# Chebyshev layer of a fused graph kernel: VectorE makes a row's low part ahead of the next attention scores

## The edit

In the loop over the rows of the first hop, `low(p, 1, ib)` stands at the head of the body and no longer behind the scores. It now also stands ahead of `plain_low` (a part of the matrix's low half, first pair only) in rows 0 to 2, and ahead of `attended` (the end of a batch's attention: division and residual) in row 3.

```diff
                 for ib in range(NB):
+                    low(p, 1, ib)
                     if p == 0 and ib < 3:
                         plain_low(ib + 2)
                     if more and ib == 3:
                         attended(S * p + S)
                     if more:
                         for t in HOP_TILES.get(ib + 1, ()):
                             scores(base + t)
-                    low(p, 1, ib)
                     if p == 0 and 3 <= ib < NB - 2:
                         plain_low(ib + 2)
                     if more and ib == 4:
```

## What the kernel has to compute

```python
# attention
h = jnp.einsum('bnf,fo->bno', x, w)
e = leaky_relu(e_src[:, :, None] + e_dst[:, None, :], 0.2)
e = jnp.where((a > 0)[None], e, -jnp.inf)
out = jnp.einsum('bij,bjo->bio', softmax(e, axis=-1), h)
...
# Chebyshev, A1 and A2 are both adj
x1 = jnp.einsum('bnf,nw->bwf', x0, A)
x2 = 2.0 * jnp.einsum('bnf,nw->bwf', x1, A) - x0
out = relu(concat([X, x1, x2, x1, x2]) @ Theta1 + bias)
```

## Baseline

| | |
|---|---|
| median of 3 runs | 879.97 us |
| the profiled execution | 881.21 us, its span 879.4 us |
| TensorE (PE) busy | 849.2 us, 97% |
| VectorE (DVE) busy | 568.8 us, 65% |
| ScalarE (ACT) busy | 294.1 us, 33% |
| scores: L1327, L1330, 64 times each | 81.5 and 78.7 us |
| exponentials, L1023, 64 times | 73.4 us |
| low part, L1381, 64 times | 26.1 us busy; 58.4 us idle ahead of it, 58.0 of them for ACT L1063 |
| attention matmuls, L689 | idle ahead of them 3.7 us, 3.5 for ACT L1023 |
| chain of work that ended last | PE 71%, DVE 20%, ACT 5% of the span |

### One profiled run, no edit

One profiled execution on the slowest core, in us unless ns is written; L12 is line 12 of the kernel. 1 busy time (PEld: TensorE's weight loads), 2 busy tenths in 40 slices (PEclk: granted clock), 3 DMA queues, 4 the chain that ended last, 5 costly groups with the idle time before them and its releaser, 6 DMA issues.

```text
span 879.4 us, 14913 instructions
## 1 busy us (share of the span) xinstructions
PE 849.2 (97%) x6107; PEld 795.7 (90%) x6107; DVE 568.8 (65%) x1382; ACT 294.1 (33%) x596; POOL 168.5 (19%) x218
## 2 busy tenths in 40 slices
PE   7999999998999959999999999999999999999996
PEld 6999999988888858999999999999998889888885
DVE  4576679997897777967695769561434233425545
ACT  5152534363251524444444444442114223210000
POOL 4143516131142500213021302120110000002222
PEclk9999999999999979999999999999999999999998
DMA  8433223133745361020102000000870000391023
GB/s 279 117 133 154 104 104 113 59 122 116 246 139 195 114 175 65 8 73 1 49 25 73 1 1 1 1 1 1 209 175 1 1 1 1 92 252 40 20 77 95
DMA packets 73555, 75.50 MB, mean 86 GB/s; under 512 B 3376, under 2 KB 63856, under 8 KB 72464
## 3 DMA queue, kind: packets, MB, share of 16 engines
q1 hardware_dynamic: 65984, 51.22, 19.8%
q0 software_dynamic: 6784, 23.21, 7.4%
q10 hardware_dynamic: 720, 0.13, 0.1%
HBM read 50.34 MB, written 24.22 MB: 85 GB/s over the span
## 4 chain that ended last, share of the span: by engine, by line
PE 71%; DVE 20%; ACT 5%; issue 2%; DMA 2%; SPq 0%; POOL 0%; POOLq 0%; DVEq 0%; ACTq 0%
PE ring L739 14%; PE ring L763 10%; PE ring L800 9%; PE att L689 8%; PE ring L638 8%; PE ring L703 6%; DVE r_plain L1327 5%; DVE r_plain L1330 5%; DVE unwanted_plain L1308 3%; PE ring L709 3%; PE ring L599 2%; PE ring L775 2%; PE ring L786 2%; ACT r_plain L1023 1%; PE ring L647 1%
## 5 line engine op out<-in xcount | busy, mean ns | idle before, releaser
L739 PE MATMUL ring<-r,at_hi 128*128 128x256 f32 x1024 | 193.0, 289 | 0.0
L739 PEld LDWEIGHTS ring<-r,at_hi 128*128 128x128 f32 x1024 | 159.9, 193 | 0.0
L739 PE MATMUL ring<-r,at_lo 128*128 128x256 f32 x512 | 145.4, 284 | 0.0
L689 PE MATMUL att<-h_ext_plain,r_plain 128*128 128x129 f32 x1024 | 125.0, 279 | 3.7 <-ACT r_plain L1023 3.5
L689 PEld LDWEIGHTS att<-h_ext_plain,r_plain 128*128 128x128 f32 x1024 | 120.1, 194 | 6.7 <-ACT r_plain L1023 6.0
L1023 ACT ACTIVATE r_plain<-r_plain,e_d 128x1024 f32<-128x1024 f32 x64 | 73.4, 1149 | 109.7 <-DVE r_plain L1330 109.7
L739 PEld LDWEIGHTS ring<-r,at_lo 128*128 128x128 f32 x512 | 98.4, 192 | 0.0
L638 PE MATMUL ring<-r,at_hi 128*128 128x256 f32 x512 | 94.4, 286 | 0.3
L1308 DVE CUSTOM_DVE_ANT_0 unwanted_plain<-r_plain 128x1024 bf16<-128x1024 bf16 x64 | 84.5, 1320 | 1.3
L1619 POOL TENSOR_TENSOR neg_m<-mv,minus_t 128x8 f32<-128x8 f32 x24 | 13.4, 557 | 374.8 <-DVE mv L1357 188.9
L763 PE MATMUL ring<-at_hi,r 128*128 128x512 f32 x256 | 82.2, 395 | 0.4
(11 more groups left out here) (150 smaller groups left out, 1454.2 us busy)
## 6 DMA issues: line engine op xcount, KB each, us to landing
r_plain<-shift_row SPq DMA_DIRECT2D x8, 1024.0 KB, 4.8
square_kept<-r POOLq DMA_DIRECT2D x32, 256.0 KB, 3.2
r_plain<-in_adj_dram SPq DMA_DIRECT2D x8, 512.0 KB, 6.9
transposed_kept<-at_hi POOLq DMA_DIRECT2D x8, 512.0 KB, 4.4
transposed_kept<-at_lo POOLq DMA_DIRECT2D x8, 512.0 KB, 5.0
r_plain<-dst_row SPq DMA_DIRECT2D x8, 512.0 KB, 4.5
r_plain<-in_adj_dram POOLq DMA_DIRECT2D x8, 512.0 KB, 4.6
at_hi<-transposed_kept SPq DMA_DIRECT2D x8, 512.0 KB, 5.8
```

What stands on the lines that cost most here:

```text
L689: last = nc.tensor.matmul(att[:, k0, k * (D + 1):(k + 1) * (D + 1)], pt(g)[:, (b0 + k) * P:(b0 + k + 1) * P], h_ext[:, b % S, jb, :], star ...
L739: nc.tensor.matmul(ring[:, b, 0:S * D], a[:, jb, ib * P:(ib + 1) * P], z(hop, lo)[:, jb, :], start=(jb == 0 and n == 0), stop=False)
```

## Forecast, written ahead of the run

TensorE was taken to bound the kernel, with VectorE's scores ending last in places in the first hop. Losses of 6.2 + 4.4 + 4.4 = 15.0 us for pairs 0 to 2 on 880 gave 895 us, between 888 and 899.

## Measured

Slower: a run takes 2.0% more time than it did.

The changed kernel took 897.76 us (median of 4 runs, 897.03 to 898.27) against 880.44 us for the kernel before: 1.0201 times as long, 95% interval 1.0185 to 1.0218. That is 17.3 us more. (One run of the kernel before took 2986.24 us; it counts in the median of its four, not in the ratio.)

A forecast was written before the change was run, and what follows sets the result against it.

The forecast's parts named there:

- No work removed, and the earlier low part worth nothing: Whole kernel: the change adds and removes no work, and nobody needs the low part before the second hop.
- Row 3 as the place of the loss: First hop, pair 1: `attended` begins 4.1 us later, the two tiles and TensorE behind them move by 4.0.
- Pair 0, 6.2 us: VectorE also makes the matrix's low half there: some 4.7 us through row 3, 1.5 more in rows 4 to 6.
- Pairs 1 and 2, 4.4 us each: First hop: 4.0 us from row 3 and 0.4 from rows 4 to 6 in pair 1, as much in pair 2.
- The 0.4 us for rows 4 to 6 in pairs 1 and 2: VectorE's waits there, with scores at 2.45 us each, still just fit and add some 0.4 us.
- the forecast 1.5 us: Rows 4 to 6: VectorE idles about 1.5 us per row, as ScalarE takes the high part behind the second exponential.
- within 2%: Whole kernel: time within 2% of the kernel before, chance 0.75.
- slower by more: Whole kernel: slower by over 2%, chance 0.23.
- The way to no loss: TensorE's work between the rows covers VectorE's later start, the second hop begins as now, time stays at 880 us.

## Review

### Why the prediction came out as it did

The main cause: in the fourth row (row 3) of the first hop of pairs 0 to 2, VectorE, which works strictly in order, now waits 3.1 to 4.7 us for the high part of that row (ScalarE's copy of the row's result, from which VectorE subtracts the low part) before it finishes the previous batch's attention and makes the scores of the two attention tiles that TensorE takes behind row 4. TensorE, which had 0.25 to 0.34 us of waiting there, runs dry for 3.74 us each time and then works for a while at half its clock. With that one low part put back behind the scores the kernel took 884.5 us against 897.8; with that one alone moved to the front of the kernel before it took 896.3 against 880.3.

- **No work removed, and the earlier low part worth nothing: right.** The second hop doesn't start earlier for it; the busy time of VectorE is 569.8 us against 568.8, and what follows pair 2 took 293.6 us in both kernels.
- **Row 3 as the place of the loss, 4.1 us for VectorE and 4.0 for TensorE: right, in both to 0.1 us.** Measured from the start of pair 1, the division that closes the attention began 4.1 us later, and the tiles behind row 4 began 3.9 us later (37.71 against 33.81 us). With the low part between that division and the scores, so that only the scores waited, TensorE's wait was 1.33 us in place of 3.74 and the kernel took 889.4 us.
- **Pair 0, 6.2 us: right in sum, 6.3 measured.** It has VectorE nearly full, as predicted: with row 3 alone moved it lost 3.6 us, with all rows but row 3 moved 2.8. The 32 matmuls behind its wait were slow as well (5.61 us), and the forecast had nothing for that, but here it cost nothing: with the wait filled by repeated matmuls and the clock at 1.00, pair 0 took 101.94 us against 101.95. VectorE's scores end last there, so leaving the clock out did no harm in this pair.
- **Pairs 1 and 2, 4.4 us each: too small; this is the term that was mis-sized.** They lost 6.0 and 4.9 us, of which 3.9 are the later start and 2.1 and 1.0 the slower matmuls behind it. The sum took the matmuls behind the wait at the speed of the kernel before, though a wait of nearly that length was itself forecast. The 32 matmuls behind it took 6.40 and 5.28 us, against 3.74 for 32 that followed without a wait, and 4.25 for the same ones in the kernel before, its 0.25 us of waiting included. The granted clock was 0.50 from 453 to 459 us in pair 1 and 0.55 from 549 to 552 us in pair 2. With TensorE running row 4's matmuls twice, so that its wait shrank to 0.86 us, the clock stayed at 1.00 and pairs 1 and 2 were 1.5 and 0.3 us shorter, in spite of the added work. The kernel before already had such a stretch, at the start of its pair 0 (a row of TensorE's timeline, then a window: busy time by engine, granted clock, DMA share, GB/s):

```profile
315.89 1.19 PE L709 MATMUL ring<-w,r_plain 128*128 128x128 f32 x4 [4.97 <-DVE r L1381]
...
315.00:318.00 3.00, 2.11 (x10) 2.14 (x11) 2.68 (x4) 2.53 (x7) 0.00 (x0) 0.50 1.04 285
```

  Behind a wait of 4.97 us the granted clock was 0.50, and 4 matmuls took 1.19 us; 4 of the same shape took 0.61 at 444.88 us. The Trainium skill ("Perfetto Trace Analysis", section on matmul optimizations) says that the engine's power follows its use, so that matmuls should run back to back in batches. These rows show its clock doing so, and not its power.
- **The 0.4 us for rows 4 to 6 in pairs 1 and 2: didn't show in the changed kernel,** where TensorE was by then later than the scores; it does show (0.5 us in each pair) where row 3's low part stays behind the scores. VectorE idled the forecast 1.5 us in rows 4 and 6, and not at all in row 5. So the two parts hide each other in some measure: 16.1 and 4.2 us alone, 17.3 together.
- **The total: 895 us predicted, 897.8 measured,** inside the range of 888 to 899. Of the 2.8 us, 1.6 and 0.5 are what pairs 1 and 2 lost beyond 4.4 each, 0.1 is pair 0, and 0.4 is that the kernel before took 880.4 us and not 880. Nothing in the forecast set the upper end of 899 by a slower clock, so that the time still fell inside the range owes something to luck. The parts left out carry the ratio to 1.0201, and its interval lies on both sides of 1.02; within 2% had been called three times as likely as slower by more.
- **The way to no loss, TensorE covering VectorE's delay with its work between the rows: not so in row 3.** From the end of row 3 to the first tile behind row 4 it now takes 7.05 us (high part, low part, the division and residual, one tile's scores, its exponential), and the only work of TensorE beside it is row 4, 3.31 us; the difference is the wait of 3.74. It did hold in rows 1 and 2 of pairs 1 and 2, where no wait arose.

### What to carry to other kernels

On an engine that works in order, a step whose input comes late must not stand ahead of work whose input is already there and whose result another engine waits for. Ask of each step when its result is needed: the low part was not needed for a whole hop, so it belongs behind the scores, and if it has to come earlier, behind all that fits into the wait for its input. When a change makes TensorE wait for some microseconds (3.74 here), price not only the wait but also the slower matmuls behind it, and ask whether something else sets the time there anyway, as VectorE did in pair 0.

### What was not expected of the hardware

The same wait of 3.74 us had a different price each time: the 32 matmuls behind it took 5.61, 6.40 and 5.28 us in pairs 0, 1 and 2. In pair 1 the granted clock was 0.50 already in the first 3 us of new work, while in pair 0 it fell later, when TensorE had been busy again for about 1.5 us: 0.92 over the 3 us from 358 comes to some 0.5 us at half speed, so from about 360.5 on. Windows of pair 0 in the kernel after:

```profile
355.00:358.00 3.00, 0.33 (x3) 0.14 (x2) 2.96 (x5) 0.22 (x1) 0.00 (x0) 1.00 0.00 0
358.00:361.00 3.00, 1.93 (x15) 1.96 (x16) 2.97 (x3) 1.69 (x2) 0.00 (x0) 0.92 0.00 0
361.00:364.00 3.00, 3.00 (x15) 2.77 (x14) 1.71 (x3) 1.59 (x3) 0.00 (x0) 0.51 0.03 5
```

Waits of 1.33 us left the clock at 1.00, and so did one of 2.41 us elsewhere in the kernel after (it ends at 205.44 us; the clock was 1.00 from 204 to 207 and on to 210). And work that is thrown away can pay: 24 matmuls more per pair, put into the wait, made pair 1 shorter by 1.5 us in the profiled execution, though the medians of the whole kernel, 896.56 and 897.76 us, are too near each other to tell by themselves.
